# A weight stack of 99 rows copied in sixteen-row parts, a split input load and moved setup loads in an audio tower kernel

## The edit

The three bias rows go to rows 96 to 98 of the stack, and the parts' 16 weight rows fill rows 0 to 95, so there are six copies of sixteen rows and three of one row. Each copy is issued as soon as its part is split. The split on VectorE goes ahead of the casts of the constants. The input load is cut in two parts, the second issued behind the first expert weights, and the ffn weights two loads later. A silu on the ones tile is issued first on ScalarE. The vectors `bqk`, `lnc` and `bv` are loaded on GpSimd's queue, `l2c` on ScalarE's. The warm matmuls go from 30 and 8 to 24 and 4.

```diff
-STACK = 6 * ROWS
+STACK = 6 * TOK + 3
-WARM = 8, 30, 8
+WARM = 8, 24, 4
 # SyncE
-            sp.dma_start(X[0:T], x.rearrange("b (t p d) -> p (b t) d", t=QT, d=TOK)).then_inc(s["ld_x"], 16)
-            for i, v in enumerate((abq, abk)):
-                sp.dma_start(bqk[:, i, :], ...)
-            sp.dma_start(lnc[:], ...)
-            sp.dma_start(bv[:], ...)
-            sp.dma_start(l2c[:], ...)
-            sp.wait_ge(s["split_rows"], 1)
-            for n, part in ((0, sp_h), (1, sp_m), (2, sp_l)):
-                sp.dma_start(Wst[ROWS * n:ROWS * (n + 1), :], part).then_inc(s["stacked"], 16)
+            xr = x.rearrange("b (t p d) -> p (b t) d", t=QT, d=TOK)
+            sp.dma_start(X[0:T, 0:8], xr[:, 0:8]).then_inc(s["ld_x0"], 16)
+            for n, part in enumerate((sp_h, sp_m, sp_l)):
+                sp.wait_ge(s["split_rows"], n + 1)
+                sp.dma_start(Wst[6 * TOK + n:6 * TOK + n + 1, :], part[TOK:ROWS]).then_inc(s["stacked"], 16)
+                sp.dma_start(Wst[TOK * n:TOK * (n + 1), :], part[0:TOK]).then_inc(s["stacked"], 16)
             for n in range(NE * DC):
                 if n == 2:
+                    sp.dma_start(X[0:T, 8:], xr[:, 8:]).then_inc(s["ld_x"], 16)
+                if n == 4:
                     sp.dma_start(Wqkv[:, :, 0:D], ...)
 # TensorE
-            pe.wait_ge(s["stacked"], 16 * 6)
+            pe.wait_ge(s["stacked"], 16 * 9)
 # ScalarE
+            act.wait_ge(s["setup_ones"], 1)
+            A(hid[:, 0, 0:128], onesb[:], ACT.Silu)
             act.wait_ge(s["ld_tok"], 16 * 7)
             act.dma_start(WoT[:], ...)
-            act.wait_ge(s["split_rows"], 1)
-            for n, part in ((3, sp_h), (4, sp_m), (5, sp_h)):
-                act.dma_start(Wst[ROWS * n:ROWS * (n + 1), :], part).then_inc(s["stacked"], 16)
+            act.dma_start(l2c[:], ...).then_inc(s["ld_wo"], 16)
+            for n, ready, part in ((3, 1, sp_h), (5, 1, sp_h), (4, 2, sp_m)):
+                act.wait_ge(s["split_rows"], ready)
+                act.dma_start(Wst[TOK * n:TOK * (n + 1), :], part[0:TOK]).then_inc(s["stacked"], 16)
             ...
-            act.wait_ge(s["ld_wo"], 16)
+            act.wait_ge(s["ld_wo"], 16 * 2)
 # VectorE
             ch.link(V.tensor_scalar(raw0[:, MID:], raw0[:, MID:], WS, None, ALU.mult))
+            (sums added to raw0, then:)
+            V.tensor_copy(sp_h, raw0).then_inc(s["split_rows"], 1)
+            dve.wait_ge(s["split_rows"], 1)
+            ch.link(V.tensor_tensor(sp_d, raw0, sp_h, ALU.subtract))
+            V.tensor_copy(sp_m, sp_d).then_inc(s["split_rows"], 1)
+            dve.wait_ge(s["split_rows"], 2)
+            V.tensor_tensor(sp_l, sp_d, sp_m, ALU.subtract).then_inc(s["split_rows"], 1)
             dve.wait_ge(s["ld_const"], 16)
             V.tensor_copy(identb[:], ident)
             ...
-            (sums added to raw0 and the split, here)
-            dve.wait_ge(s["ld_x"], 16)
+            dve.wait_ge(s["ld_x0"], 16)
             def tok_split(i):
+                if i > 1:
+                    dve.wait_ge(s["ld_x"], 16)
 # GpSimd
+            po.wait_ge(s["split_rows"], 1)
+            for i, v in enumerate((abq, abk)):
+                P.dma_start(bqk[:, i, :], ...)
+            P.dma_start(lnc[:], ...)
+            P.dma_start(bv[:], ...)
```

More of the change, by code:

```diff
@@ L299, in build @@
         YB, CB, VB, RING = (1, 2), (0, 7), (3, 4), (5, 6)
-        names = """ld_const ld_x ld_tok ld_wo ld_attn ld_ffn ld_vec ld_wgu0 ld_wgu1 w_high w_split d_high d_split ld_wd0 ld_wd1 stacked
+        names = """ld_const ld_x0 ld_x ld_tok ld_wo ld_attn ld_ffn ld_vec ld_wgu0 ld_wgu1 w_high w_split d_high d_split ld_wd0 ld_wd1 stacked
         setup_dve setup_ones setup_rows setup_consts setup_wt_ps setup_wt_high setup_wt setup_scaled setup_fold setup_l2 setup_wo_high setup_wo csum_ps
@@ L962, in tok_silu @@
                         w_first_part(i, m // 4)
+            act.wait_ge(s["setup_ones"], 1)
+            A(hid[:, 0, 0:128], onesb[:], ACT.Silu)
             act.wait_ge(s["ld_tok"], 16 * 7)
             act.dma_start(WoT[:], tWo.rearrange("(c p) d -> p c d", p=128)).then_inc(s["ld_wo"], 16)
-            act.wait_ge(s["split_rows"], 1)
-            for n, part in ((3, sp_h), (4, sp_m), (5, sp_h)):
-                act.dma_start(Wst[ROWS * n:ROWS * (n + 1), :], part).then_inc(s["stacked"], 16)
+            act.dma_start(l2c[:], ln2.rearrange("(c p) -> p c", p=128), allow_slow_non_contiguous=True).then_inc(s["ld_wo"], 16)
+            for n, ready, part in ((3, 1, sp_h), (5, 1, sp_h), (4, 2, sp_m)):
+                act.wait_ge(s["split_rows"], ready)
+                act.dma_start(Wst[TOK * n:TOK * (n + 1), :], part[0:TOK]).then_inc(s["stacked"], 16)
             for w, a in enumerate((aWq, aWk, aWv)):
                 act.dma_start(rawW[:, w], a.rearrange("(c p) h -> p c h", p=128)).then_inc(s["ld_attn"], 16)
-            act.wait_ge(s["ld_wo"], 16)
+            act.wait_ge(s["ld_wo"], 16 * 2)
             A(flat(WoH), flat(WoT), ACT.Copy, scale=WS).then_inc(s["setup_wo_high"], 1)
@@ L1130, in step @@
                 b_squares(k3)
-            act.wait_ge(s["ld_vec"], 16 * 5)
+            act.wait_ge(s["ld_vec"], 16 * 4)
             act.wait_ge(s["tok_h0"], NT // 2 + 1)
@@ L1194, in _ @@
             V = nc.vector
-            ch = Chain(dve, s["setup_dve"], 0, 12)
+            ch = Chain(dve, s["setup_dve"], 0, 3)
             V.memset(onesb[:], 1.0).then_inc(s["setup_ones"], 1)
@@ L1203, in _ @@
             V.memset(epsc[:, 1], EPS * WS * WS)
[L1204 to L1207, removed]
+            xparts = xst[0:T, :, 0:6 * TOK].rearrange("p q (n w) -> p q n w", w=TOK)
+            V.memset(xst[:], 1.0)
             for r in hid_rows:
@@ L1214, in _ @@
             ch.link(V.tensor_scalar(raw0[:, MID:], raw0[:, MID:], WS, None, ALU.mult))
+            for i, (a, n) in enumerate(((0, 512), (512, 512), (MID, D))):
+                dve.wait_ge(s["csum_ps"], i + 1)
+                last = V.scalar_tensor_tensor(raw0[:, a:a + n], bank(i, (512,))[0:ROWS, 0:n], WS if a == MID else 1.0,
+                                              raw0[:, a:a + n], ALU.mult, ALU.add)
+            ch.link(last)
+            V.tensor_copy(sp_h, raw0).then_inc(s["split_rows"], 1)
[4 more added lines that the diff above has]
+            V.tensor_tensor(sp_l, sp_d, sp_m, ALU.subtract).then_inc(s["split_rows"], 1)
             dve.wait_ge(s["ld_const"], 16)
@@ L1239, in tok_split @@
                 xi = X[0:T, 4 * i:4 * i + 4, :]
-                part = lambda n: xparts[:, :, n, 0:TOK]
+                part = lambda n: xparts[:, :, n]
                 ch.link(V.tensor_copy(part(0), xi))
@@ L1260, in setup_value_bias @@
             def setup_value_bias():
+                dve.wait_ge(s["ld_vec"], 16 * 4)
                 bs, bd = bvw[0:3], bvd[0:3]
                 bp = [bvp[0:3, n] for n in range(3)]
-                ch = Chain(dve, s["setup_dve"], 0, 13, 5)
+                ch = Chain(dve, s["setup_dve"], 0, 11, 3)
                 ch.link(V.tensor_scalar(bs, bv[0:3], WS, None, ALU.mult))
@@ L1341, in _ @@
             V.scalar_tensor_tensor(flat(WoL), flat(WoT), WS, flat(WoH), ALU.mult, ALU.subtract).then_inc(s["setup_wo"], 1)
-            dve.wait_ge(s["ld_vec"], 16 * 5)
+            dve.wait_ge(s["ld_wo"], 16 * 2)
             V.tensor_scalar(l2w[:], l2c[:].unsqueeze(1).to_broadcast([128, NE, DC]), WS, None, ALU.mult).then_inc(s["setup_l2"], 1)
@@ L1840, in step @@
                 b_rope_sin(k2)
+            po.wait_ge(s["split_rows"], 1)
+            row = lambda v: v.rearrange("(o n) -> o n", o=1)
+            for i, v in enumerate((abq, abk)):
+                P.dma_start(bqk[:, i, :], v.rearrange("(c p) -> p c", p=128), allow_slow_non_contiguous=True).then_inc(s["ld_vec"], 16)
+            P.dma_start(lnc[:], ln1.rearrange("(c p) -> p c", p=128), allow_slow_non_contiguous=True).then_inc(s["ld_vec"], 16)
+            P.dma_start(bv[:], row(abv).to_broadcast([128, D])).then_inc(s["ld_vec"], 16)
             po.wait_ge(s["tok_h0"], NT // 2 + 1)
```

## The program it belongs to

```python
x = xp.reshape(B, n, 16)                          # B = 16, n = 250 tokens a row of x
xm = concatenate([x, ones], -1)                   # 32 features
hid = silu(xm @ W_h + b_h)                        # 32 -> 1024
h = hid @ W_o + b_o + xm @ W_r + b_r              # 1024 -> 256, plus a 32 -> 256 path
h = h + attention(layernorm(h))
h = h + ffn(layernorm(h))                         # attention, then 8 experts, top 2
```

## Where the time went without the edit

| what | value |
| --- | --- |
| median of 3 runs | 1058.62 us |
| the profiled execution, own time | 1055.39 us |
| its span in the trace | 1053.5 us |
| TensorE matmul busy | 912.8 us, 87% |
| VectorE busy | 696.6 us, 66% |
| ScalarE busy | 526.5 us, 50% |
| GpSimd busy | 325.8 us, 31% |
| mean granted TensorE clock | 0.931 |

### One profiled run, no edit

How to read it: one execution, slowest core, us unless ns; L and a number is a source line. 1 busy time by engine, 2 the same in 40 slices (tenths; PEclk the granted TensorE clock), 3 DMA queues, 4 the chain that set the end, 5 groups by cost and what they waited for, 6 DMA issues and landing times.

```text
span 1053.5 us, 22540 instructions
## 1 busy us (share of the span) xinstructions
PE 912.8 (87%) x6404; PEld 595.2 (56%) x6405; DVE 696.6 (66%) x1919; ACT 526.5 (50%) x1150; POOL 325.8 (31%) x515
## 2 busy tenths in 40 slices
PE   6799965799999999999899757379999999999960
PEld 2488754556666666666666423236666666666640
DVE  4588843789999999999898826524444444444435
ACT  1777713367677667666566544223333333333320
POOL 0000001124444444444444321413333333333330
PEclk8799987899999999999999968679999999999985
DMA  6222200001110101111111212323333333333339
GB/s 161 62 81 81 82 1 0 1 2 32 32 28 26 27 27 31 27 30 31 31 31 32 72 40 91 103 47 62 60 55 59 61 61 52 61 61 58 55 42 311
DMA packets 68557, 58.04 MB, mean 55 GB/s; under 512 B 25774, under 2 KB 60240, under 8 KB 68519
## 3 DMA queue, kind: packets, MB, share of 16 engines
q1 hardware_dynamic: 43529, 33.11, 11.9%
q0 software_dynamic: 18272, 17.83, 10.2%
q10 hardware_dynamic: 6718, 6.61, 1.9%
HBM read 29.76 MB, written 27.18 MB: 54 GB/s over the span
## 4 chain that ended last, share of the span: by engine, by line
PE 74%; DVE 7%; DMA 7%; ACT 4%; SPq 3%; issue 3%; POOL 1%; POOLq 0%; DVEq 0%; ACTq 0%
PE bank L878 17%; PE bank L893 9%; PE bank L566 6%; PE bank L606 4%; PE bank L714 4%; PE bank L752 3%; PE bank L736 3%; PE bank L679 3%; PE bank L739 3%; PE bank L885 3%; PE bank L710 3%; PE bank L632 2%; PE bank L777 2%; DMA x_rows<-pool 2%; PE bank L761 2%
## 5 line engine op out<-in xcount | busy, mean ns | idle before, releaser
L878 PE MATMUL bank<-WH,pool 128*128 x560 | 190.9, 382 | 1.1 <-DVE pool L1698 1.1
L1711 DVE TENSOR_TENSOR pool<-bank,pool 128x256 f16<-128x256 f32 x140 | 52.9, 419 | 166.4 <-ACT pool L1147 163.8
L1483 DVE TENSOR_REDUCE pool<-bank 125x4 f32<-125x500 f32 x192 | 125.1, 673 | 11.3 <-PE bank L714 6.6
L1867 POOL DMA_INDIRECT h_rows<-pool x70 | 108.9, 1556 | 24.2 <-issue 24.2
L1056 ACT ACTIVATE pool<-bank 125x500 f32<-125x500 f32 x192 | 106.8, 612 | 8.9 <-PE bank L739 8.4
L878 PE MATMUL bank<-WL,pool 128*128 x280 | 106.9, 382 | 0.0
L893 PE MATMUL bank<-pool 128*128 x840 | 105.1, 274 | 2.0 <-DVE pool L1711 1.4
L893 PEld LDWEIGHTS bank<-pool 128*128 128x128 f16 x840 | 75.7, 97 | 36.1 <-issue 25.9
L1744 POOL TENSOR_TENSOR gate_p<-mhalf 1x1 f32<-1x1 f32 x134 | 28.4, 212 | 218.2 <-DMA h_rows<-pool 129.0
L1157 ACT ACTIVATE pool<-bank,pool 128x256 f32<-128x256 f32 x70 | 33.2, 474 | 125.0 <-PE bank L893 125.0
L566 PE MATMUL bank<-pool 128*128 128x256 f16 x768 | 90.3, 274 | 1.1 <-DVE pool L1308 1.1
(11 more groups left out here) (259 smaller groups left out, 2003.1 us busy)
## 6 DMA issues: line engine op xcount, KB each, us to landing
pool<-x_rows SPq DMA_DIRECT2D x70, 128.0 KB, 2.3
pool<-in_L_ffn_Wg SPq DMA_DIRECT2D x16, 256.0 KB, 2.7
pool<-in_L_ffn_Wu SPq DMA_DIRECT2D x16, 256.0 KB, 3.0
pool<-in_L_ffn_Wd SPq DMA_DIRECT2D x8, 512.0 KB, 4.0
h_rows<-pool SPq DMA_DIRECT2D x16, 250.0 KB
pool<-h_rows SPq DMA_DIRECT2D x8, 448.0 KB
out<-pool ACTq DMA_DIRECT2D x8, 448.0 KB
pool<-x_rows SPq DMA_DIRECT2D x70, 6.0 KB, 1.6
```

The costliest lines, as they stand in the source:

```text
L878: last = mm(bank((G, U)[which], (F,)), xp[:, c], flat(wp[:, ds(e, 1), c, F * which:F * (which + 1)]), start=(c == 0 and n == 0), stop=(c = ...
L1483: V.tensor_reduce(heads_, bank(RING[n % 2], (2, 2, T), parts=T), AX.X, ALU.max).then_inc(s["b_s_max"], 1)
L1711: last = V.tensor_tensor(gaTl[:, half], bank((3, 5)[n], (2, 128)), gaTh[:, half], ALU.subtract)
L1867: P.indirect_dma_start(out=h2_rows, out_offset=bass.IndirectOffsetOnAxis(ap=meta[k].bitcast(i32)[:, NE:NE + 1], axis=0), in_=yo[par], in_o ...
```

## Expected

The prediction took the start to be bound by SyncE's queue and the wait for the stack's copies before the first hidden matmul. Its terms summed as 1058.6 - 15 + 0.5 = 1044 us, range 1040.5 to 1049 us.

## Measured

Faster: a run takes 1.2% less time than it did.

The changed kernel takes 1046.07 us (median of 4 runs, 1044.95 to 1047.44) where the kernel before takes 1058.67 us (4 runs, 1058.55 to 1060.89). The ratio is 0.9877, with a 95% interval of 0.9857 to 0.9896: 12.6 us less.

What follows compares the result with a forecast made beforehand.

Steps and rivals of the forecast that it cites:

- What bounds the kernel there: Before the first hidden matmul at 31.56 us: the chain waits 10.18 us on SyncE's queue, then 13.03 us for the stack's copies.
- Seventeen-row copies pile up on few DMA engines: In the 13.03 us wait for the stack: seventeen-row copies crowd few engines; sixteen-row copies spread out, landing in some two microseconds.
- Earlier split and copies issued part by part: At the weight split in the start: its last part ends at 12.7 us instead of 14.29, the last issue at 14 us.
- The copies land two microseconds after the last issue: At the stack's copies: issued by 14 us, landed about 16 us; first hidden matmul about 16.5 us, a gain of 15 us.
- A higher clock at the start, worth little: At the first hidden matmuls: clock above 0.50 after a shorter pause, little gain since ScalarE and VectorE pace the first tiles.
- Half a microsecond for the second part of the input: On SyncE's queue: 3,000 remaining input packets ahead of the next expert weights could cost 1 us; the sum counts 0.5.

## Looking back

### Why the prediction was right in direction and 2 us short

The prediction was 1044 us, 1040.5 to 1049, and faster; measured were 1046.07 us, where the kernel before took 1058.67. The main cause of the gain is that the first hidden matmul, which waits for the copies into the weight stack, starts at 19.95 us instead of 31.56. Two things brought that about, copies of sixteen rows instead of seventeen and an earlier split and issue. The steps of the prediction in turn:

**What bounds the kernel there: right.** It held that the first hidden matmul, at 31.56 us before, waits for the copies into the weight stack, and that every microsecond there is one of the whole time. The first hidden matmul came 11.61 us earlier and the median fell by 12.6 us; the one profiled pair was 8.4 us apart, with a profiled execution of before 3.3 us under its median. From the first hidden matmul to the last one of the first output tile it took 10.55 us before and 10.55 us after.

**Seventeen-row copies pile up on few DMA engines: right as far as the traces show.** The row count alone is worth 3.8 to 6.4 of the 11.61 us. With the sixteen-row and one-row copies alone in the kernel before, the first hidden matmul started 6.43 us earlier (25.13 us) and the kernel took 1052.22 us; the last copy landed 4.39 us after its issue instead of 13.03. With seventeen-row copies put back in the changed kernel, loads issued behind them took 12.4 and 14.9 us to land, the stack was complete 14.9 us after the first issue instead of 11.0, and the kernel took 1050.95 us. No record here names the engine of a copy, but in the kernel before, with the stack unfinished, there is this stretch (us, busy time of five engines, granted clock, DMA share, GB/s):

```profile
27.00:28.50 1.50, 0.00 (x0) 0.00 (x0) 0.00 (x0) 0.00 (x0) 0.00 (x0) 0.50 0.06 24
```

A share of 0.06 of sixteen engines is as much as one engine, kept busy, makes, and 24 GB/s were moved, where all sixteen moved 360 between 22 and 24 us; which engine it was the row does not say. With the sixteen-row copies alone in the kernel before, the engines were 0.93 busy from 20 to 26 us, the stretch in which the stack became complete. The six copies of 42.5 KB took 17.2 us from the first issue at 14.32 to the landing at 31.52 us, 15 GB/s. The Trainium skill, "DMA: Bandwidth & Descriptors", section "Why a DMA increments its semaphore by 16 and not by 1", says that a copy runs on the largest number of engines up to 16 that divides the size of its slowest dimension; worked out for these copies, whose slowest dimension is their rows, that is one engine for 17 rows and all 16 for 16. The stretch at 0.06 agrees with that.

**Earlier split and copies issued part by part: right.** This is the other part: with seventeen-row copies but all the rest of the change the first hidden matmul came 5.77 us earlier, although the sum matmuls ahead of the split were 2 us slower in that execution. The estimate for the end of the split, 12.7 us, was met (12.70), as was that for ScalarE's copy (16.2; measured 16.16). Which part of this gain belongs to the shorter queue of SyncE, to the order of the split and to the split input load was not tried apart, nor were the fewer warm matmuls and the silu table, whose load no longer stands between the setup and the first silu.

**The copies land two microseconds after the last issue: the step that failed.** The prediction put the last issue at 14 us, the landing at about 16 us and the first hidden matmul at 16.5 us, for a gain of 15 us. The last copy was issued at 13.29 us, earlier than that, but landed 6.61 us later, and the matmul started at 19.95 us, 3.45 us late. That the whole time is off by 2 us and not 3.45 lies within the spread of the runs (1044.95 to 1047.44). The cause is the three attention weight loads, 768 KB, which ScalarE issues from 11.78 us on, just ahead of that copy. They stood ahead of the last copy in the kernel before as well (issued from 16.83 us on, the copy at 18.49), and the DMA engines were full there from 20 to 26 us (1.05 busy); the prediction read only a quiet stretch of that wait, 0.20 busy between 26 and 28 us, and left other loads out of its two microseconds. With these loads alone moved to SyncE's queue behind the expert weights, the last copy took 2.5 us at most, the first hidden matmul started at 15.98 us, and the kernel took 1043.88 us, near the predicted 1044; but the ratios to before, 0.9873 (0.9842 to 0.9904) for that run and 0.9877 (0.9857 to 0.9896) for the change, overlap, so the cause is shown at the copy and at the matmul, not in the whole time. With the expert weights held back instead and the attention weights left where they were, the copy still took 5.58 us. The same page of the Trainium skill, section "Queues, rings and completion order", says that an engine takes packets in turn from the queues that have work for it. That agrees in kind with a copy that is slowed by loads on the other queue; no record here shows the turns or why they cost it 3 to 4 us.

**A higher clock at the start, worth little: wrong, and without effect there.** Before as after, the granted clock was 0.50, the 1.2 GHz level, when the hidden matmuls began, and the first took 0.61 us. With the attention weights moved there was hardly a pause, and the first four took 1.00 us together; but the way to the end of the first output tile was still about 10.6 us, since TensorE stood idle there 0.4 to 0.8 us at a time for ScalarE and VectorE. Behind that tile the clock did count: in that run it fell to 0.50 from 26 to 32 us, 24 output matmuls took 4.60 us instead of 2.79, and of the lead of 3.97 us over the changed kernel 2.0 us were left at the tokenizer's end.

**Half a microsecond for the second part of the input: not seen.** From the first hidden matmul to the last output matmul of the tokenizer it took 112.8 us before and 113.0 us after, and SyncE issued the next expert weights when VectorE freed their buffer.

### What to carry to other kernels

Look at the row count of a copy into SBUF. Here sixteen rows and an odd row in a copy of its own, instead of seventeen rows in one, cut the wait after the last issue from 13.03 to 4.39 us, with nearly the same bytes (247.5 KB for 255). When one cause of a late transfer is taken away, look at what else is in flight beside it: here loads issued ahead of it on the other queue cost it 3 to 4 us, while those behind it on its own queue did it no harm. A wait on DMA with idle DMA engines (0.20 busy) and one with full ones (1.01) look the same in the chain and need different cures: the busy share tells them apart, read over the whole wait and not over one stretch of it.

### What the runs showed of the hardware that was not expected

The last 40 KB copy on SyncE's queue took 2.2 to 2.5 us to land when the attention weights were not on ScalarE's queue, and 5.6 to 6.6 us with these 768 KB issued there just ahead of it. Copies of 2.5 KB, issued with it, took up to 5.2 us in the same place.

The six small float32 matmuls that sum the weight rows took 2.30 us in most traces and 4.42 us in two, with the same row of warm matmuls before them and a granted clock of 1.00 in the stretch from 5.00 to 7.30 us in both cases. The granted clock in the rows does not tell these paces apart: the warm matmuls from 3 to 5 us stand at 1.00 too and came 0.43 us apart, where in the changed kernel those at 1.00 from 12 us on came 0.21 us apart. The slower sums moved the whole start by 1.9 to 2.0 us, about as much as the timed runs of one kernel lie apart (1044.95 to 1047.44 us for the changed one). Whether this makes their spread was not tried.
